# Two chained cross attentions on one core: scores and exponentials of the first layer kept in PSUM, and n times u1 of two blocks placed between the rstds

**Profiler page.** How to read it: one execution, slowest core, us unless ns; L and a number is a source line. 1 busy time by engine, 2 the same in 40 slices (tenths; PEclk the granted TensorE clock), 3 DMA queues, 4 the chain that set the end, 5 groups by cost and what they waited for, 6 DMA issues and landing times.

```text
span 727.5 us, 12504 instructions
## 1 busy us (share of the span) xinstructions
PE 691.4 (95%) x4107; PEld 598.8 (82%) x4107; DVE 571.3 (79%) x1235; ACT 429.7 (59%) x1040; POOL 495.7 (68%) x391
## 2 busy tenths in 40 slices
PE   8987999999999999999999999999999999999987
PEld 6864888888888888888888888888888888888876
DVE  4899587877968787787878778787877779787764
ACT  2745557466565756656575665757565575656542
POOL 0276958769495876949586794958678494957680
PEclk9999999999999999999999999999999999999999
DMA  8801004040120404012040402104040210401003
GB/s 296 282 1 57 32 1 145 1 145 0 47 97 0 144 0 144 0 61 83 0 144 0 144 0 84 61 0 144 0 144 0 90 55 0 144 0 59 1 0 117
DMA packets 30336, 49.50 MB, mean 68 GB/s; under 512 B 2160, under 2 KB 10352, under 8 KB 30320
## 3 DMA queue, kind: packets, MB, share of 16 engines
q1 hardware_dynamic: 30320, 49.29, 20.0%
HBM read 32.51 MB, written 16.78 MB: 68 GB/s over the span
## 4 chain that ended last, share of the span: by engine, by line
PE 51%; POOL 25%; issue 8%; ACT 8%; DVE 6%; DMA 1%; SPq 0%; POOLq 0%; DVEq 0%; ACTq 0%
PE bank L388 46%; POOL xprod L1177 10%; POOL r L1200 8%; PE bank L395 4%; POOL prod L1168 4%; ACT xT_hi L635 3%; POOL y_lo L1183 2%; ACT prod L721 2%; DVE n L835 1%; PE bank L408 1%; DVE n L1001 1%; ACT cn_even_hi L751 1%; ACT cT_even_hi L635 1%; ACT cn_odd_hi L751 1%; DMA wk_sb<-in_L_xattn_Wk_dram 1%
## 5 line engine op out<-in xcount | busy, mean ns | idle before, releaser
L1160 POOL TENSOR_TENSOR rstd<-var_eps,minus_half 128x2 f32<-128x2 f32 x32 | 22.4, 699 | 115.5 <-DVE var_eps L997 115.5
L633 ACT ACTIVATE y_hi<-bank,terms 128x512 fp32r<-128x512 f32 x64 | 44.1, 689 | 77.5 <-PE bank L388 77.2
L809 DVE SCALAR_TENSOR_TENSOR y_lo<-bank,terms,y_hi 128x512 fp32r<-128x512 f32 x64 | 45.6, 745 | 55.0 <-ACT y_hi L633 55.0
L1168 POOL TENSOR_TENSOR prod<-n,u_b 128x512 f32<-128x512 f32 x64 | 84.2, 1340 | 0.1
L1207 POOL TENSOR_TENSOR r<-r,beta_b 128x512 f32<-128x512 f32 x60 | 76.1, 1288 | 0.0
L1200 POOL TENSOR_TENSOR r<-n,gamma_b 128x512 f32<-128x512 f32 x60 | 75.7, 1307 | 0.0
L388 PE MATMUL bank<-xT_hi,wqk_hi 128*128 128x512 f32 x128 | 52.7, 412 | 14.9 <-DVE xT_lo L811 14.9
L965 DVE SCALAR_TENSOR_TENSOR w_lo<-e,rinv,w_hi 128x256 fp32r<-128x256 f32 x64 | 58.8, 976 | 4.1 <-ACT w_hi L700 4.1
L635 ACT ACTIVATE pc_hi<-bank 128x512 fp32r<-128x512 f32 x32 | 19.1, 598 | 68.4 <-PE bank L388 68.4
L635 ACT ACTIVATE xT_hi<-bank 128x512 fp32r<-128x512 f32 x64 | 33.0, 605 | 37.1 <-PE bank L395 37.1
L974 DVE SCALAR_TENSOR_TENSOR r<-bank,rinv,r 128x512 f32<-128x512 f32 x60 | 44.6, 745 | 12.7 <-PE bank L388 12.7
(11 more groups left out here) (197 smaller groups left out, 2413.5 us busy)
## 6 DMA issues: line engine op xcount, KB each, us to landing
out_dram<-r SPq DMA_DIRECT2D x15, 1024.0 KB, 5.0
x_even<-in_x_dram SPq DMA_DIRECT2D x8, 1024.0 KB, 7.4
ctxn<-in_ctx_dram SPq DMA_DIRECT2D x16, 512.0 KB, 5.5
x_odd<-in_x_dram SPq DMA_DIRECT2D x8, 1024.0 KB, 7.3
wq_sb<-in_L_xattn_Wq_dram SPq DMA_DIRECT2D x4, 256.0 KB, 3.2
wk_sb<-in_L_xattn_Wk_dram SPq DMA_DIRECT2D x2, 512.0 KB, 7.6
wv_sb<-in_L_xattn_Wv_dram SPq DMA_DIRECT2D x2, 512.0 KB, 9.6
wq_sb<-in_L_xattn_Wq_dram SPq DMA_DIRECT2D x1, 1024.0 KB, 11.4
```

Source lines behind the costliest of these rows:

```text
L633: i = act.activation(dst, at((name, k))[:], ACT.Identity, bias=bias)
L809: i = dve.scalar_tensor_tensor(dst, src, bias, high.bitcast(F32), ALU.add, ALU.subtract)
L1160: pool.tensor_tensor(rstd[:, q], var_eps[:, q], minus_half[:, q], ALU.pow).then_inc(rstd_ready, 1)
L1168: pool.tensor_tensor(prod[j % 2][:], N[:, j, :], u_b[1][:], ALU.mult).then_inc(prod_ready, 1)
```

**Starting point.**

| what | before |
|---|---|
| time, median of 3 | 729.48 us (728.43 to 730.53) |
| profiled execution's own time | 729.61 us |
| its span | 727.5 us |
| TensorE busy (PE) | 691.4 us, 95% |
| TensorE weight loads (PEld) | 598.8 us, 82% |
| VectorE busy (DVE) | 571.3 us, 79% |
| ScalarE busy (ACT) | 429.7 us, 59% |
| GpSimd busy (POOL) | 495.7 us, 68% |
| mean of one low part of a weight, L965 | 976 ns (64 of them) |

**Reference program.**

```python
def layer0(emb, latent):                    # emb (32,256,512), latent (32,256,256)
    q, k, v = emb @ Wq + bq, latent @ Wk + bk, latent @ Wv + bv
    w = einsum('bte,bme->btm', q, k) * scale
    w = softmax(w, axis=1)                  # over the query rows t
    x = einsum('btm,bme->bte', w, v) + emb
    mu, var = mean(x, -1), var(x, -1)
    return (x - mu) * rsqrt(var + 1e-6) * gamma + beta

def layer1(query, key):                     # query is the result of layer0
    Q, K, V = query @ Wq + bq, key @ Wk + bk, key @ Wv + bv
    weights = softmax(einsum('bqd,bkd->bqk', Q, K) * scale, axis=-1)
    return query + einsum('bqk,bkh->bqh', weights, V) @ Wo + bo
```

**Modification.**

`E0` is gone. The sums, the exponentials and both reads of them for the weights use the PSUM bank of the scores, which is released after the last low part instead of after the sums; one semaphore count per sequence replaces one per tile. The diagonal of the row sums gets a small buffer of its own. On GpSimd the products of n and u1 of blocks 0 and 1 move from the start of the next iteration to the place between the two rstds (in the iteration before the last, behind both), and wait for both blocks of n; all four additions of beta come ahead of the biases. On ScalarE the sums of those products move to the end of the iteration and those of blocks 2 and 3 ahead of y. In the first body the sums of the x products come before `prepare1c`.

```diff
--- before.py
+++ after.py
@@ -186,7 +186,7 @@
             xprod = sb("xprod", [P, J, D], scope=between_projections)
         XT = pair("xT", [P, KD, J * P])
         Y = pair("y", [P, KC, J * P])
-        E0 = sb("e0", [P, 2, RM, T])
+        diagonal = sb("diagonal", [P, J * P])
         N = sb("n", [P, J, D])
         rs = sb("rs", [P, J])
         prod = [sb("prod0", [P, D]), sb("prod1", [P, D])]
@@ -256,7 +256,7 @@
         bvwo_ready, beta_added = sem("bvwo_ready"), sem("beta_added_to_bo")
         prep_hi = sem("prep_hi")
         hi = {n: sem(f"{n}_hi_ready") for n in ("xT", "cT", "cn", "y", "w", "wc", "nT", "y1", "pt", "pc")}
-        cn_lo, w_lo, w_lo_added = sem("cn_lo_ready"), sem("w_lo_ready"), sem("w_lo_added")
+        cn_lo, w_lo_added = sem("cn_lo_ready"), sem("w_lo_added")
         r0_ready, r0s_ready, exp0_ready = sem("r0_ready"), sem("r0s_ready"), sem("exp0_ready")
         xprod_ready, r1s_ready = sem("xprod_ready"), sem("r1s_ready")
         neg0_ready, rinv0_ready = sem("neg0_ready"), sem("rinv0_ready")
@@ -279,6 +279,10 @@
             eng.wait_ge(emptied[BANK[name, k]], it.fill((name, k)))
 
         before_last = Iteration(PAIRS, PAIRS - 1)
+
+        def probs0(b, mt):
+
+            return at(("s0", b))[:, mt * T:(mt + 1) * T]
 
         def residual_of(it):
 
@@ -544,7 +548,7 @@
                 end(mm, name, b)
 
             def weigh0(it, b):
-                pe.wait_ge(w_lo, it.times(2 * RM, (b + 1) * RM))
+                wait_emptied(pe, it, "s0", b)
                 if b == 0:
                     pe.wait_ge(cn_lo, it.times(1, 1))
                 weigh(it, "wc", b, CN[it.parity], W)
@@ -685,19 +689,18 @@
             def softmax0(it):
 
                 for b in range(2):
-                    act.wait_ge(neg0_ready, it.times(2, b + 1))
                     for mt in range(RM):
                         q = b * RM + mt
-                        if mt == RM - 1:
-                            wait_emptied(act, it, "s0", b)
-                        e = act.activation(E0[:, b, mt, :], E0[:, b, mt, :], ACT.Exp, scale=-1.0,
+                        if mt == 0:
+                            act.wait_ge(neg0_ready, it.times(2, b + 1))
+                        e = act.activation(probs0(b, mt), probs0(b, mt), ACT.Exp, scale=-1.0,
                                            bias=neg0[:, q:q + 1], accum_out=sum0[:, q:q + 1])
                     e.then_inc(exp0_ready, 1)
                 for b in range(2):
                     act.wait_ge(rinv0_ready, it.times(2, b + 1))
                     for mt in range(RM):
                         q = b * RM + mt
-                        act.activation(W[0][:, b, mt, :], E0[:, b, mt, :], ACT.Copy,
+                        act.activation(W[0][:, b, mt, :], probs0(b, mt), ACT.Copy,
                                        scale=rinv0[:, q:q + 1]).then_inc(hi["w"], 1)
 
             def softmax1(it):
@@ -714,10 +717,10 @@
                 wait_emptied(act, it, "rs")
                 act.activation(bias[j], bv0_b[:], ACT.Copy, scale=rs[:, j:j + 1]).then_inc(bias_ready, 1)
 
-            def row_terms(it, blocks):
+            def row_terms(it, blocks, back):
 
                 for j in blocks:
-                    act.wait_ge(prod_ready, it.times(J, j + 1 - J))
+                    act.wait_ge(prod_ready, it.times(J, j + 1 - back * J))
                     act.activation(prod[j % 2][:], prod[j % 2][:], ACT.Copy,
                                    accum_out=r1[:, j:j + 1]).then_inc(r1_ready, 1)
 
@@ -752,7 +755,8 @@
                     if begin_it:
                         cut_v0(it)
                 if it.back:
-                    row_terms(it, (0, 1))
+                    row_terms(it, (2, 3), 1)
+                    shifted_row_terms(it)
                 if it.front:
                     for c in range(KC):
                         round_bank(it, "y", c, Y[0][:, c, :], bias=ccol[0][:, c:c + 1])
@@ -763,9 +767,6 @@
                         round_bank(it, "nT", k, NT[0][:, k, :])
                 if it.front:
                     copy_bank(it, "rb", 0, RB[:])
-                if it.back:
-                    row_terms(it, (2, 3))
-                    shifted_row_terms(it)
                 if it.front:
                     softmax0(it)
                 if begin_it:
@@ -784,14 +785,17 @@
                 if it.back:
                     softmax1(it)
                 if begin_it:
+                    next_row_terms0(it)
                     prepare1c(it)
                 if it.back:
                     for b in range(2):
                         round_bank(it, "pt", b, halves(PT[0], b))
                     for b in range(2):
                         round_bank(it, "pc", b, halves(PC[0], b))
-                if it.more:
+                if it.more and it.back:
                     next_row_terms0(it)
+                if it.front:
+                    row_terms(it, (0, 1), 0)
 
             run(act, iteration)
 
@@ -935,10 +939,10 @@
                     dve.memset(waited[:, b:b + 1], 0.0)
                     for mt in range(RM):
                         q = b * RM + mt
-                        i = dve.tensor_tensor_reduce(E0[:, b, mt, :], at(("s0", b))[:, mt * T:(mt + 1) * T],
+                        i = dve.tensor_tensor_reduce(probs0(b, mt), probs0(b, mt),
                                                      RB[:, b * T:(b + 1) * T], -1.0, -LOWEST, ALU.add, ALU.min,
                                                      neg0[:, q:q + 1])
-                        i.then_inc(*((emptied[BANK["s0", b]], 1) if mt == RM - 1 else (neg0_ready, 1)))
+                    i.then_inc(neg0_ready, 1)
 
             def maxima1(it):
 
@@ -961,10 +965,11 @@
                 for b in range(2):
                     for mt in range(RM):
                         q = b * RM + mt
-                        dve.wait_ge(hi["w"], it.times(2 * RM, q + 1))
-                        dve.scalar_tensor_tensor(W[1][:, b, mt, :], E0[:, b, mt, :], rinv0[:, q:q + 1],
-                                                 W[0][:, b, mt, :].bitcast(F32), ALU.mult, ALU.subtract)\
-                           .then_inc(w_lo, 1)
+                        if mt == 0:
+                            dve.wait_ge(hi["w"], it.times(2 * RM, (b + 1) * RM))
+                        i = dve.scalar_tensor_tensor(W[1][:, b, mt, :], probs0(b, mt), rinv0[:, q:q + 1],
+                                                     W[0][:, b, mt, :].bitcast(F32), ALU.mult, ALU.subtract)
+                    i.then_inc(emptied[BANK["s0", b]], 1)
 
             def output(it, j, name="out", pair_of=None):
 
@@ -1105,7 +1110,7 @@
                     for j in range(J):
                         q = slice(j * P, (j + 1) * P)
 
-                        i = dve.tensor_tensor_reduce(halves(E0, 0)[:, q], at(("rs", 0))[:, q], ident[:], 1.0, 0.0,
+                        i = dve.tensor_tensor_reduce(diagonal[:, q], at(("rs", 0))[:, q], ident[:], 1.0, 0.0,
                                                      ALU.mult, ALU.add, rs[:, j:j + 1])
                     i.then_inc(emptied[BANK["rs", 0]], 1)
                     for b in range(2):
@@ -1153,18 +1158,16 @@
                     pool.tensor_tensor(wq1_sb[:, 0:half, :], wq1_sb[:, 0:half, :], wq1_sb[:, half:2 * half, :],
                                        ALU.add).then_inc(bvwo_ready, 1)
 
-            def rstds(it):
-                for b in range(2):
-                    pool.wait_ge(var_ready, it.times(2, b + 1))
-                    q = slice(b * RT, (b + 1) * RT)
-                    pool.tensor_tensor(rstd[:, q], var_eps[:, q], minus_half[:, q], ALU.pow).then_inc(rstd_ready, 1)
-
-            def row_products(it, blocks):
+            def rstd_of(it, b):
+                pool.wait_ge(var_ready, it.times(2, b + 1))
+                q = slice(b * RT, (b + 1) * RT)
+                pool.tensor_tensor(rstd[:, q], var_eps[:, q], minus_half[:, q], ALU.pow).then_inc(rstd_ready, 1)
+
+            def row_products(it, blocks, back):
                 for j in blocks:
-                    pool.wait_ge(n_ready, it.times(J, j + 1 - J))
-
+                    pool.wait_ge(n_ready, it.times(J, max(j, blocks[-1]) + 1 - back * J))
                     if j >= 2:
-                        pool.wait_ge(r1_ready, it.times(J, j - 1 - J))
+                        pool.wait_ge(r1_ready, it.times(J, j - 1 - back * J))
                     pool.tensor_tensor(prod[j % 2][:], N[:, j, :], u_b[1][:], ALU.mult).then_inc(prod_ready, 1)
 
             def next_column_products(it):
@@ -1179,7 +1182,7 @@
 
             def add_w_lo(it):
 
-                pool.wait_ge(w_lo, it.times(2 * RM, 2 * RM))
+                wait_emptied(pool, it, "s0", 1)
                 pool.tensor_tensor(w_lo_sum.rearrange("p (b t) -> p b t", b=2), W[1][:, :, 0, :].bitcast(F32),
                                    W[1][:, :, 1, :].bitcast(F32), ALU.add).then_inc(w_lo_added, 1)
 
@@ -1208,32 +1211,34 @@
 
             def iteration(it):
```

(18 more changed lines are left out.)

**Forecast.** The prediction took TensorE to bound the kernel, standing still about 1.4 us per 42 us iteration. It took 12 us of the xT wait and 6 us of the low-weights wait: 729.5 - 18 = 711.5 us, range 706 to 720.

**Effect.** The kernel now needs 3.2% less time.

The changed kernel takes 706.3 us (median of 4, 704.98 to 707.38) where the kernel before, on the same chip, takes 730.0 us (728.43 to 730.83): a ratio of 0.9677, 95% interval 0.9652 to 0.9701, so 3.2% faster.

A forecast was written before the change was run, and what follows sets the result against it.

The forecast's parts named there:

- the larger part: TensorE's xT wait, 14.9 us in 15 iterations: products moved between the rstds let normalisation take 1.0 us, not 2.76; 12 us taken.
- the second stop: TensorE's wait for GpSimd's sum of the low weights, 6.4 us in 13 iterations; most goes, 6 us taken.
- The second rstd: On GpSimd: moved products end near 358.7, some 1.6 us ahead of this rstd at 360.36, and should not delay it.
- The low weights: VectorE's low parts of the weights, 4.06 us for four; with exponentials in PSUM about 0.5 us each, 2 us less.
- TensorE's two listed waits: Waits for xT, 14.9 us, and the low weights' sum, 6.4 us; together 21.3 us, the most reachable in the steady part.
- the longest xT wait: TensorE's longest wait for the low part of xT, 3.0 us, which may be start-up that stays.
- The way to slower: Late products hold the second rstd 2.7 us: 14 us more wait against 6 us gained, about 737 us; slower 0.03.

The follow-up runs named there:

- E0: Not a run: the buffer in SBUF that held the first layer's sums and exponentials in the kernel before; the change keeps them in the PSUM bank of the scores.

**Why the prediction was right, and where its steps were wrong.**

The forecast was 711.5 us, 706 to 720; the kernel took 706.3 us against 730.0, at the very edge of the range. The direction and the mechanism of the larger part were right; the forecast time was 5 us too high, since the stops were priced at less than they cost, and the PSUM part, which the prediction counted on, turned out not to be needed.

**The main cause.** GpSimd's products of n and u1 used to run beside VectorE's normalisation of blocks 2 and 3 and made it take 2.76 us for two instead of 0.99. The outputs and the low part of xT stood behind it in VectorE's queue, and TensorE waited 0.86 us in each iteration. Between the rstds the products meet nothing of the kind. GpSimd also comes to its x products 2.5 us sooner (10.28 us behind the start of the context transposes instead of 12.80; the prediction had 2.7), and this ends the second stop, the one ahead of the row sums: the low weights now meet less of the x products, and the sum of them is ready in time. With the new order alone, the exponentials left in SBUF, the kernel took 705.7 us beside 728.3 us, and an iteration 40.23 us instead of 42.12; with the whole change it was 40.24.

The Trainium skill ("SBUF — State Buffer", "SBUF: two separate sides") says that VectorE and GpSimd share a pair of SBUF ports, taken whole by a VectorE instruction in a two-port mode, or by one with two SBUF inputs against a GpSimd instruction that reads SBUF. The traces agree on which instructions are slowed: n from SBUF took 535 ns at the least and up to 1501 ns beside GpSimd. The low weights with both inputs in SBUF took 471 ns at the least, up to 1522 ns beside the x products in a kernel whose only edit made the products of n and u1 wait for all of n, and once 3279 ns in the kernel before; with one input in PSUM all 64 took 473 to 484 ns, GpSimd or not. The page has the later of the two engines wait for the whole instruction of the other. The trace shows less than that: n of two blocks and GpSimd's two products, 0.99 and 2.57 us when apart, were done 2.98 us after the first start and not 3.56 us, and nearly all of the delay was VectorE's.

**The second rstd.** The prediction said that the moved products would end 1.6 us ahead of the rstd of blocks 2 and 3 and not delay it. GpSimd idled 1.72 us ahead of that rstd. Right.

**The low weights.** The prediction put them at 0.5 us each with the exponentials in PSUM; measured 0.48. Right in size. It booked 6 us for the end of this stop, on PSUM and on GpSimd's earlier start together. That was too little: with the PSUM part alone the kernel took 717.4 us beside 728.3, 11 us less, 0.80 us in each iteration. And it did not say that either alone is enough: the new order starts the x products earlier, so that even with `E0` in SBUF the four low weights take 2.86 us, and the stop is gone. The two gains don't add: 10.9 us for PSUM and 22.7 us for the order would make 33.6 us, and together they made 23.7 us.

**The size.** The prediction called TensorE's two listed waits, 21.3 us in the trace, the most that the steady part can give, and took 18 us. The stops cost 1.11 and 0.77 us an iteration and not the listed 0.86 and 0.49, since the view counts the matmul at the restart, which overlaps nothing, as busy. The fourteen iterations of the steady part gave 25.4 us (22.5 in twelve, 1.7 and 1.2 in the two beside them), 4.1 more than that ceiling, and the sum had taken another 3.3 off it: 7.4 us short. Against that the start gave 1.3 us and the end took 3.1, so the forecast was 5.6 us short in the span. Calling the listed waits a ceiling is the step that failed.

**The start-up.** The prediction thought that the longest xT wait, 3.0 us, might be start-up that stays. It fell to 2.0 us, as it did with the products of n and u1 merely made to wait; with the exponentials in PSUM and the old order it was 4.1 us. A wait at the first context transposes grew from 0.7 to 1.6 us, in all three kernels with the new order and in none of the others. From the transposes that spread the first row terms to the row sums of the next pair it is 59.31 us before (30.07 to 89.38) and 59.30 after (28.78 to 88.08), but 60.27 us in the kernel that differs from the changed one in its last iteration alone, so single traces don't settle what the new order is worth there. The 1.3 us gained ahead of it came with a shorter wait for the DMA of a weight (1.57 us before, 0.44 after), which the change doesn't touch: that part is luck.

**What was not foreseen.** In the last iteration ScalarE now sums the products of blocks 2 and 3 ahead of rounding nT, and with no front work between them TensorE waits 3.0 us for the low part of nT. The end took 52.4 us instead of 49.3. With ScalarE's old order put back in the last iteration alone the end took 49.2 us and the kernel 703.3 us. About half of the difference goes with where TensorE's clock fell, as far as single traces show it: with the new order but a granted clock that fell in the transposes of n and not in the projection behind them, the end took 50.8 us.

**The way to slower** was, in the prediction, a second rstd held back by late products, 737 us. It did not come. With the products merely made to wait for all of n, at their old place, n took 0.99 us for two as well, but the kernel still took 722.2 us: GpSimd was late instead, and the wait ahead of the row sums grew from 6.4 to 18.1 us. So taking the overlap away is one part of the matter, and using GpSimd's idle time ahead of the next iteration the other.

**What to carry to other kernels.**

Read a slow VectorE instruction by its shortest and longest time: 535 and 1501 ns for the same shape were here the sign that another engine was in its way, and an idle stretch of that engine a few us earlier was the place for its work. When two waits hang on the same engine's queue, removing one can enlarge the other or remove it for free, so their prices can't be added; try each alone. After a reordering for the loop, look at the last iteration, where the work that hid the new order is missing.

**What the runs showed of the hardware.**

- The cost of the overlap falls mostly on VectorE: beside each other, n took 2.76 us for two instead of 0.99, and GpSimd's two products 2.70 us instead of 2.57; the four low weights took 4.06 us instead of 1.66 (from PSUM), and GpSimd's four x products 5.45 us instead of 5.04 (in the changed kernel). Where in its instruction VectorE is held was not looked at.
- A stop of TensorE cost 0.25 to 0.28 us more than the wait that the profile lists (1.11 for 0.86, 0.77 for 0.49).
- Behind nearly equal pauses in the last iteration, 2.42 and 2.43 us, TensorE's granted clock fell at different places, and where it fell mattered. With the new order and `E0` in SBUF it was 0.68 on average in the transposes of n right behind the pause, a mixture of the levels of 1.2 and 2.4 GHz, ahead of another wait; the projection behind took 7.4 us (675.96 to 683.39). In the changed kernel it was 1.00 in the transposes and in the next pause, of 3.00 us, and fell only in the projection behind that one, 0.77, which took 9.0 us (676.18 to 685.18). The Trainium skill ("TensorE: Matmul & The Clock Gate", "What's actually happening") says of the rise of the clock that its point varies, since the monitor that sets it runs freely and isn't reset when a kernel starts. These two traces are in line with that for a fall.
